# One block for the whole program: stage borders by semaphores, memory at fixed addresses, context values loaded in the first stage

**Profile.** One profiled execution on the slowest core, in us unless ns is written; L12 is line 12 of the kernel. 1 busy time (PEld: TensorE's weight loads), 2 busy tenths in 40 slices (PEclk: granted clock), 3 DMA queues, 4 the chain that ended last, 5 costly groups with the idle time before them and its releaser, 6 DMA issues. The chain is left out here.

```text
span 681.0 us, 13051 instructions; the slowest of 8 cores (665.3 to 681.0 us)
## 1 busy us (share of the span) xinstructions
PE 610.5 (90%) x5151; PEld 446.4 (66%) x5151; DVE 415.8 (61%) x999; ACT 348.5 (51%) x698; POOL 56.1 (8%) x77
## 2 busy tenths in 40 slices
PE   5699999999994999789989999998999989995995
PEld 3345555556993679745567777654687779994684
DVE  5666556553441454569788887897788865333325
ACT  2888887885221222357566555675556532221230
POOL 3000000000230003300000000000000002750000
PEclk9799999999997899979999999999999999997899
DMA  8500000000167024760000000000000001557000
GB/s 237 185 1 2 2 3 1 2 3 19 50 228 232 38 70 141 238 240 1 1 1 1 1 1 1 1 0 1 1 1 1 1 1 55 178 164 227 7 1 12
DMA packets 17318, 40.05 MB, mean 59 GB/s; under 512 B 1922, under 2 KB 12038, under 8 KB 17002
## 3 DMA queue, kind: packets, MB, share of 16 engines
q1 hardware_dynamic: 17258, 39.22, 17.9%
HBM read 39.01 MB, written 0.20 MB: 58 GB/s over the span
## 5 line engine op out<-in xcount | busy, mean ns | idle before, releaser
L600 ACT ACTIVATE a_pr<-psum 128x800 f32<-128x800 f32 (+1 forms) x96 | 80.2, 837 | 11.0 <-PE psum L508 4.3
L866 PE MATMUL psum<-XT,W 128*128 128x200 f32 x448 | 84.8, 334 | 0.0
L932 POOL TENSOR_TENSOR m_h<-m_hu,m_WB 128x200 f32<-128x200 f32 x56 | 37.0, 664 | 559.4 <-ACT m_WB L919 516.2
L1802 ACT ACTIVATE g_pt<-psum 128x500 f16<-128x500 f32 (+1 forms) x96 | 44.4, 499 | 66.0 <-PE psum L1699 66.0
L1630 PE MATMUL psum<-g_Wkv,ctx_parts 128*128 128x512 f16 (+1 forms) x288 | 70.9, 389 | 5.4 <-PEq L817 5.4
L1689 PE MATMUL psum<-g_KT,g_QT 128*100 128x512 f16 (+1 forms) x288 | 64.6, 369 | 12.3 <-ACT g_pr L1791 11.7
L866 PEld LDWEIGHTS psum<-XT,W 128*128 128x128 f32 x448 | 75.4, 190 | 0.1
L1895 DVE TENSOR_TENSOR g_pt<-psum,g_pt 128x500 f16<-128x500 f32 (+1 forms) x96 | 51.7, 568 | 17.2 <-ACT g_pt L1802 17.1
L1883 DVE TENSOR_REDUCE g_mx<-psum 100x1 f32<-100x512 f32 (+1 forms) x96 | 58.4, 654 | 5.3 <-PE psum L1689 4.6
L1689 PEld LDWEIGHTS psum<-g_KT,g_QT 128*100 128x100 f16 x288 | 33.9, 124 | 38.2 <-ACT g_pr L1791 16.9
L906 ACT ACTIVATE m_th<-psum 128x200 f32<-128x200 f32 x56 | 18.9, 337 | 70.1 <-PE psum L866 70.1
(11 more groups left out here) (276 smaller groups left out, 948.8 us busy)
## 6 DMA issues: line engine op xcount, KB each, us to landing
W<-in_L_W SPq DMA_DIRECT2D x28, 768.0 KB, 5.4
c_values<-in_ctx SPq DMA_DIRECT2D x4, 1280.0 KB
h_ctxT<-in_ctxT SPq DMA_DIRECT2D x2, 1444.0 KB, 12.6
g_Wq<-in_L_Wq SPq DMA_DIRECT2D x1, 2048.0 KB, 12.2
g_Wo<-in_L_Wo SPq DMA_DIRECT2D x1, 2048.0 KB, 18.9
c_values<-in_ctx SPq DMA_DIRECT2D x8, 82.0 KB
h_Wkv<-in_L_WkvT SPq DMA_DIRECT2D x1, 512.0 KB, 11.9
g_raw<-in_L_Wk SPq DMA_DIRECT2D x1, 512.0 KB, 4.1
```

The source lines that it names most:

```text
L600: nc.scalar.activation(pr[0:m, n % 2, r, :, :], k.psum[0:m, bank:bank + 2, 0:4 * S], ACT.Exp).then_inc(exp_done, 1)
L866: last = nc.tensor.matmul(k.psum[:, at + c % BUF, 0:T], weights.gate_up(first + c, n, w), k.XT[:, w, :], start=(w == 0), stop=(w == DC - 1))
```

**Old kernel.**

- time, median of 3 runs: 681.68 us (681.54 to 682.42)
- span of the profiled execution, slowest core (core 3): 681.0 us
- spans of the other cores: 665.3 to 678.2 us
- PE busy: 610.5 us (90%)
- DVE busy: 415.8 us (61%)
- ACT busy: 348.5 us (51%)
- POOL busy: 56.1 us (8%)
- moved by DMA: 40.05 MB, mean 59 GB/s

**Task.**

```python
x = x + _L0_xattn_ref(_layernorm(x), ctx_2048, ...)      # 32 heads of 8
x = x + _L0_ffn_ref(_layernorm(x), ...)                  # 8 experts, top 2
x = x + _L1_xattn_ref(_layernorm(x), ctx_2048, mask)     # one wide head, masked
x = x + _L1_ffn_ref(_layernorm(x), ...)                  # 8 experts, top 2
x = x + _L2_xattn_ref(_layernorm(x), ctx_2048, ...)      # 16 heads of 128, 4 key heads
x = x + _L2_ffn_ref(_layernorm(x), ...)                  # 32 experts, top 8
x = x + _L3_xattn_ref(_layernorm(x), ctx_2048, ...)      # one wide head, own tokens added
x = x + _L3_ffn_ref(_layernorm(x), ...)                  # quantised linear layer
```

**Change tried.** All nine stages run in one block: each stage is now a function that returns its part for each engine, and the engines run the parts one after the other. Where a stage's first instruction needs the last of the stage before, it waits on a semaphore. Semaphores that recur from stage to stage (layernorm, mixture, wide attention) are counted on instead of cleared. SBUF tiles get fixed addresses, with the context values and the grouped and wide weights in areas that no other stage then in work uses. The context values of w1 are loaded in the first stage, the mask after the first pair of m0, the grouped weights in m0 instead of in m1. The final product of p3 goes to one PSUM bank, and w3 waits for two counts of p3. The core of the diff, indentation left out of account:

```diff
+class Signal:
+    def __init__(self, sem, base):
+        self.sem, self.base = sem, base
+    def __call__(self, value):
+        return self.sem, self.base + value
+class Chain:
+    def __call__(self, eng, ins):
+        self.count += 1
+        ins.then_inc(self.sem, 1)
+        eng.wait_ge(self.sem, self.count)
+class Room:
+    def sb(self, name, shape, dt=F32):
+        ...
+        t = self.k.nc.alloc_sbuf_tensor_at(name, shape, dt, offset=self.at)
...
-    def clear_retired(self):
-        for s in self.retired:
-            self.nc.sync.sem_clear(s)
...
+    def tally(self, name, count):
+        if name not in self.counted:
+            self.counted[name] = Signal(self.sem(name), 0)
+        now = self.counted[name]
+        self.counted[name] = Signal(now.sem, now.base + count)
+        return now
...
-    def dve(self, dve):
+    def dve(self, dve, added=None):
         for b in range(B):
+            if added:
+                dve.wait_ge(*added(b))
             vector.bn_stats(...)
...
# heads32: SyncE's loads of the first stage
             for n in range(SLOTS):
                 weights.load(sp)
+        soon(sp)
...
# mixture
-        with nc.Block() as block:
-            @block.sync
-            def _(sp):
-                if soon:
-                    soon(sp)
-                k.clear_retired()
+    def run_sp(sp):
                 for n in range(NC // GROUP):
-                    sp.wait_ge(d_done, (n + 1) * GROUP)
+            sp.wait_ge(*d_done((n + 1) * GROUP))
                     weights.load(sp)
-                    if n == NC // GROUP - SLOTS and prefetch:
-                        prefetch(sp)
+            if n in loads:
+                loads[n](sp)
...
-                dve.wait_ge(y_done, 1)
-                nc.vector.tensor_tensor(k.X[:], ..., k.X[:], ALU.add)
+        dve.wait_ge(*y_done(1))
+        nc.vector.tensor_tensor(k.X[:], ..., k.X[:], ALU.add).then_inc(x_added.sem, 1)
...
# wide_projections
-                        last = nc.tensor.transpose(k.psum[:, K + w, o * P:(o + 1) * P], ...)
+                last = nc.tensor.transpose(k.psum[:, K, w * D + o * P:w * D + (o + 1) * P], ...)
...
+        last.then_inc(ww.made, 1)
...
# wide_attention
-    OUT, OWN = (7, 6), 6
+    OUT, OWN = (7, 6), 7
...
                 if new:
+            pe.wait_ge(new.made, 1)
                     own_scores(0)
                     own_scores(1)
...
# program
+        a0 = heads32(..., room(free, LATE), c1.load)
+        m0 = mixture(..., loads={0: c1.load_mask, 4: gw.load_soon, 7: gw.load}, beside=c1)
+        w1 = wide_attention(k, "w1", masks, m0, c1)
+        m1 = mixture(..., loads={}, beside=gw)
+        g2 = grouped_attention(k, room(free, WEIGHTS), room(LATE), m1, gw)
+        m2 = mixture(..., loads={8: late_loads}, beside=ww)
+        p3 = wide_projections(k, "p3", last, m2, ww)
+        w3 = wide_attention(k, "w3", last, p3, c3, new=ww)
+        q3 = quantised_layer(k, last, w3, ww, out)
+        with nc.Block() as block:
+            @block.sync
+            def _(sp):
+                a0.sp(sp)
+                m0.sp(sp)
+                m1.sp(sp)
+                m2.sp(sp)
+                q3.sp(sp)
...
```

More of the change, by code:

```diff
@@ L57, in equal_runs, with __init__ @@
     return runs
+class Signal:
[4 more added lines that the diff above has]
+class Chain:
+    def __init__(self, k, name):
+        self.sem, self.count = k.sem(name), 0
+    def __call__(self, eng, ins):
[3 more added lines that the diff above has]
+class Room:
+    def __init__(self, k, at, end):
+        self.k, self.at, self.end = k, at, end
+    def sb(self, name, shape, dt=F32):
+        size = SIZES[dt]
+        for n in shape[1:]:
+            size *= n
+        t = self.k.nc.alloc_sbuf_tensor_at(name, shape, dt, offset=self.at)
+        self.at += -(-size // 32) * 32
+        assert self.at <= self.end, (name, self.at, self.end)
+        return t
+class Stage:
+    def __init__(self, pe, act, dve, pool=None, sp=None, added=None):
+        self.pe, self.act, self.dve, self.pool, self.sp, self.added = pe, act, dve, pool, sp, added
 def wait(eng, sem, value):
@@ L63, in wait @@
         return
-    eng.wait_ge(sem, value)
+    if isinstance(sem, Signal):
+        eng.wait_ge(*sem(value))
+    else:
+        eng.wait_ge(sem, value)
 def keep_warm(k, bank, count):
@@ new lines, in heads32_attention @@
+    kv_done, v_ready, sq_ready, ssq_ready, ln_ready, rk_ready = (sem(n) for n in ("kv", "v", "sq", "ssq", "ln", "rk"))
+    kn_ready, kh_ready, ks_ready, kt_done, kt_ready = (sem(n) for n in ("kn", "kh", "ks", "ktd", "ktr"))
+    s_done, exp_done, pv_done = (sem(n) for n in ("s", "exp", "pv"))
+    ot_ready, o_done, o_read, rs_ready = (sem(n) for n in ("ot", "o", "oread", "rs"))
+    x_added = k.tally("x", B)
+    KV, KT, SC, PV = 0, 1, 2, 6
+    ktp = k.psum[:, KT, :].bitcast(F16)
+    parts = k.context
@@ new lines, in heads32_attention, with undo, run_pool, run_pe @@
+    ln = Layernorm(k, "ln0", room, (SC, SC + 1))
+    queries = Queries(k, room, Wq, wq_in, ctx_in, wkv_in, qbd, cleared, (PV, SC + 2, SC + 1))
+    def undo(n):
+        return 1.0 if n < WHOLE else parts.undo_kv[0:MSZ[n % MT], n // MT:n // MT + 1]
+    def run_sp(sp):
+        start.sp(sp)
+    def run_pool(pool):
+        start.pool(pool)
+    def run_pe(pe):
+        def project(n):
+            b, t = divmod(n, MT)
+            at = slice(MOFF[t], MOFF[t] + MSZ[t])
+            wait(pe, kn_ready, n)
+            wait(pe, v_ready, n)
+            if n == 0:
+                pe.wait_ge(ctx_in[0], 16)
+                pe.wait_ge(wkv_in, 16)
+            if n < WHOLE:
+                pairs = [(ctxT[:, b, w, at], Wkv[:, w, :]) for w in range(DC)]
+            else:
+                pe.wait_ge(parts.low_ready, SPLITS.index((b, t // PIECE)) + 1)
+                pe.wait_ge(parts.wl_ready, 1)
+                pairs = [(parts.parts[:, b, x, w, at], parts.Wkv_parts[:, y, w, :])
+                         for w in range(DC) for x, y in ((0, 0), (0, 1), (1, 0))]
+            for j, (tokens, weights) in enumerate(pairs):
+                last = nc.tensor.matmul(k.psum[0:MSZ[t], KV, :], tokens, weights, start=(j == 0), stop=(j == len(pairs) - 1))
+            last.then_inc(kv_done, 1)
+        def transpose(n):
+            t = n % MT
+            pe.wait_ge(ks_ready, n + 1)
+            wait(pe, kt_ready, n)
+            flat = ks[:, n % 2, :, :, :].rearrange("p h s d -> p (h s d)")
+            for g in range(G0):
+                last = nc.tensor.transpose(ktp[:, g * P:g * P + MSZ[t]], flat[0:MSZ[t], g * P:(g + 1) * P],
+                                           k.ident16[0:MSZ[t], 0:MSZ[t]])
+            last.then_inc(kt_done, 1)
+        def scores(n, r):
+            b, t = divmod(n, MT)
+            if n == 0 and r == 0:
+                pe.wait_ge(queries.qbd_ready, 2 * B)
+                pe.wait_ge(parts.roots_ready, 1)
+            if r == 0:
+                pe.wait_ge(kt_ready, n + 1)
+            if t == LO - LS - 1 and r < 2 and b > 0:
+                pe.wait_ge(o_read, 2 * (b - 1) + r + 1)
+            wait(pe, exp_done, 4 * n + r - 1)
+            for g in (2 * r, 2 * r + 1):
+                last = nc.tensor.matmul(k.psum[0:MSZ[t], SC + 2 * (r % 2) + g % 2, 0:4 * S],
+                                        kt[:, n % 2, g, 0:MSZ[t]],
+                                        qbd[:, b, g, :, :].rearrange("p h n -> p (h n)"),
+                                        start=True, stop=True)
+            last.then_inc(s_done, 1)
+        def values(n, r):
+            b, t = divmod(n, MT)
+            if r == 0:
+                pe.wait_ge(v_ready, n + 1)
+                if t == 0:
+                    wait(pe, ot_ready, 2 * b)
+            pe.wait_ge(exp_done, 4 * n + r + 1)
+            for g in (2 * r, 2 * r + 1):
+                for h in range(4):
+                    last = nc.tensor.matmul(
+                        k.psum[32 * h:32 * h + 32, PV + g // 4, (g % 4) * S:(g % 4 + 1) * S],
+                        vs[0:MSZ[t], n % VS, 4 * g + h, :], pr[0:MSZ[t], n % 2, r, g % 2, h * S:(h + 1) * S],
+                        start=(t == 0 and g % 4 == 0), stop=(t == MT - 1), skip_group_check=True)
+            if r == 3:
+                last.then_inc(pv_done, 1)
+        def outputs(n):
+            b = n // MT
+            for r in range(2):
+                pe.wait_ge(ot_ready, 2 * b + r + 1)
+                pe.wait_ge(exp_done, 4 * min(n + LO - LS - 1, NT - 1) + 3 + r)
+                for g in range(4):
+                    last = nc.tensor.transpose(k.psum[0:S, SC + 2 * r, g * P:(g + 1) * P],
+                                               ot[:, r, g * S:(g + 1) * S], k.ident[:])
+                last.then_inc(o_done, 1)
+        def step(s):
+            if s - LO >= 0 and (s - LO) % MT == MT - 1:
+                outputs(s - LO)
+            for r in range(4):
+                if s >= LS and s - LS < NT:
+                    scores(s - LS, r)
```

(241 more changed lines are left out.)

2020 lines of the change are left out of this document (845 added, 1175 removed).

**Forecast.** The prediction took time at the borders between the nine stages to be lost whole: 21.1 us there plus 2.5 us of clock, so 681.7 - 23.6, about 658 us, with 652.5 to 664 in 8 cases of 10.

**After the run.** Faster: a run takes 3.7% less time than it did.

Run beside each other, the changed kernel takes 657.21 us (median of 4, 655.99 to 658.99) and the kernel before 682.05 us; the ratio is 0.9625, with a 95% interval of 0.9597 to 0.9652. The spans of the profiled executions say the same: 681.0 us on the slowest core before, 655.9 us after. The ratio goes by the fast executions alone; one of the kernel before's four, 699.67 us, was a slow one.

What follows compares the result with a forecast made beforehand.

Steps and rivals of the forecast that it cites:

- The main cause: Ends of m0, m1, m2: the block waits for SyncE, still issuing; about 7.5, 5.3 and 6.3 us on core 3.
- the first of the three borders: m0 to w1: VectorE done at 207.8 us, SyncE issuing to 215.0; about 7.5 us to gain.
- the other two: Borders after m1 and m2: 5.39 and 6.37 us idle at TensorE's sequencer, taken for SyncE's issuing too.
- The sum at the borders: All stage borders on core 3: mixture ends, four plain borders (about 1.2), p3 to w3 (about 0.8); together 21.1 us.
- Its term for m1: Border after m1: 5.3 us gained, as TensorE's projections no longer wait for the block.
- The clock's term: Stages w1 and p3: without gaps the clock no longer falls, an estimated gain of 2.5 us.
- the loads' new places are off the path: Context values queue behind the first stage's needs, grouped weights have all of w1 to land; no cost counted.
- The way to a slower kernel: TensorE without rests gets four per cent less clock over some 660 us: 26 us, ending near 685; slower given 0.03.

**Why the prediction was right.**

The prediction was 658 us, and 657.21 us was measured, in its range of 652.5 to 664. The main cause was forecast rightly; that the total came within 1 us is in part luck.

The main cause is that a mixture's block ends only when SyncE has issued its last transfer, and that every engine stands idle until then. In the kernel before, VectorE stood idle for 7.60, 4.66 and 6.37 us on core 3 behind the three mixtures; in the changed kernel for 0.03 or 0.04. With nine blocks kept and only SyncE's issues moved behind the borders the waits were 0.3 us each. With one block and a wait for SyncE put back at each mixture's end the kernel took 697.49 us where the kernel before took 699.18 and the changed one 682.58 on the same chip: by their ratio, 1.0004 (0.9972 to 1.0036), this wait is worth the whole change.

The prediction read SyncE's part only at the first of the three borders and took the other two for the same thing from idle time alone. That was right: SyncE's last issues there ended 0.4 and 0.6 us before the next stage began, and moving the issues removed all three waits.

The sum at the borders, 21.1 us on core 3, fits: the waits that went there are 7.57, 4.63 and 6.33 us behind the mixtures, 1.15 at four plain borders and 0.93 between p3 and w3, together 20.6. Its term for m1, 5.3 us, was TensorE's idle time; the path ran through VectorE, whose wait was 4.66, and m1 became 4.65 us shorter.

The clock's term, 2.5 us for w1 and p3 together, was too small. The direction was right: behind the gaps the first 10 us of both stages ran at a granted clock near 0.50. On core 3, w1 became 4.18 us shorter and p3 with w3 5.20, of which borders explain 0.3 and 1.2; that leaves 3.9 and 4.0 us, at a mean clock that rose from 0.84 and 0.89 to 1.00. g2, also behind a gap, became 2.0 us shorter beyond its border; the term left it out. The row that the term was judged from holds 14 of 16 keep_warm matmuls at 3.33 us; all 16 took 3.75 us before and 1.95 after.

So core 3 became 30.3 us faster, where 23.6 were forecast. The total fits because the forecast took core 3's sum off the whole kernel's time, as if core 3 stayed the slowest. It did not. Core 0 had waited 5.40, 1.05 and 6.33 us behind the mixtures, 12.8 us where core 3 waited 18.6; it became 9.4 us faster and is now the slowest, 5.2 us above core 3. On it w1 takes 27.39 us at a clock of 0.94, where it took 27.19 before, and m1 and m2 together are 5.0 us longer than the same work was without the waits. Of the 6.7 us that core 3 won beyond its forecast, the chip as a whole did not win 5.2.

That the loads' new places are off the path was right: with one block and the loads put back in their old places the pairs of cores with a mean clock of 0.96 or more took 653.1 to 656.3 us, against 652.9 to 657.0 for the changed kernel on the same chip (three pairs each). Fixed addresses and the changed use of the PSUM banks were not measured by themselves.

The way to a slower kernel, less clock for a TensorE without rests, did not decide the time. On the first chip the mean clock of the eight cores rose from 0.976 to 0.988, though on three cores (0, 2 and 5) it fell by 0.002 to 0.004. But it is not refuted in small: on every core m1 or m2 was 1.7 us or more longer, at a lower clock, than the same work before. On other chips a stretch at about 0.8 costs either kernel time, and the kernels that don't wait at the mixtures' ends had it in more pairs of cores (59 of 68, against 67 of 96 for those that wait).

**What to carry to other kernels.**

A block's end waits for every engine, and for the one that only issues transfers too. When rows show idle time at a border with all the computing engines done, look at what the issuing queue does just then: if its last issues take microseconds each and end just ahead of the next stage, they are the border. Either let nobody wait for it, or issue behind the border; but then the next border or the data's first use may wait, as p3's border (3.00 us) and w1 (1.36 and 0.90 us) did when the issues were moved. A gap on TensorE of 5 us or more cost more than its length here, for the matmuls behind it started at the lower clock. And a sum read on the slowest core is a sum for that core: where the waits differ from core to core (12.7 to 20.0 us here), another core can become the slowest, so read them on all.

**What the runs showed of the hardware.**

**An issue is cheap or dear by what is queued.** The last weight load of m0 took SyncE 0.33 us in the changed kernel (at 204.15 us), with little queued ahead of it. One of the last of m1 took 8.86 us in one block with the old loads (at 267.47 us), about 3 us behind the issue of the grouped weights, 4 MB. The Trainium skill, page "Perfetto Trace Analysis", section "DMA Instruction — HWDGE (DVE, Sync)", says that such a row lasts until the descriptors are made and the sequencer is free, and leaves out the movement of the data. The trace agrees as to the sequencer: its next issue starts where the row ends, and the block's end did too.

**A gap lowers the clock of what follows.** The same 16 keep_warm matmuls took 3.75 us behind a gap of 8.33 us and 1.95 us behind none. In 5 us windows of the kernel before on core 3 the granted clock was 1.00 up to 210 us, 0.64 in the idle 5 us, 0.50, the lower level, in the next two windows, and 1.00 again from 225 us. The granted clock of w1 was 0.84 to 0.95 on the eight cores of the kernel before, and 1.00 on seven cores of the changed one, where w1 takes 25.7 us. The Trainium skill, page "TensorE: Matmul & The Clock Gate", section "What's actually happening", says that a monitor sets the clock by how busy TensorE has lately been; by that rule, the trace agrees.

**A second state near 0.8 under full load.** In the later comparisons, on other chips than the first, core 3 of the changed kernel and of the kernel before had a granted clock of 0.81 over 20 us in which TensorE was busy all 20.00 us, and the stage m0 of the changed kernel took 46.5 us in place of 40.8. That is neither of the two levels of 1.2 and 2.4 GHz but between them (1.94 GHz if 1.00 is 2.4). The Trainium skill, page "TensorE: Matmul & The Clock Gate", section "Seeing it yourself", describes a limiter of peak current that holds a whole die at 13/16 (81.2%) of the clock; the size agrees with the trace. The extent does not: here pairs of cores had it and the pair beside them on the die did not (with one block and the old loads, cores 4 and 5 took 653.1 and 650.7 us at 0.989, cores 6 and 7 681.9 and 680.7 at 0.935). On core 3 it began near 180 us and ended near 340 us, in the middle of g2's work. The kernel with nine blocks and late issues had a clock of 0.79 again in p3 and w3 (47.7 us on core 0, where cores 6 and 7 of the same execution took 39.5 and 40.2 at 1.00). Why it starts and ends there was not tried.
